# Edge products of a graph network: key matmuls of a group together, alternating between the two partition halves

## The chip, the cores and the metric

One core of a Trainium2 chip runs the whole program; the other cores are idle. The metric is the device time of one execution in microseconds: 7717.17 us before (median of 3 runs, 7714.17 to 7722.68). The engines are TensorE (PE in the profile, with its weight loads as PEld), VectorE (DVE), ScalarE (ACT), GpSimd (POOL) and SyncE (SP).

## The reference, cut to what matters

6250 nodes of 64 features, 200,000 edges sorted by destination. Four layers, each followed by a layer norm. The change touches the first alone, an attention over the edges that end in a node:

```python
src_h = h[src]                                                   # 64 features of the source node
se = jnp.concatenate([src_h, eh], axis=-1)                       # with 64 features of the edge
msg = jax.nn.leaky_relu(se @ W_msg, NEG_SLOPE)
q = jnp.concatenate([qrh, qeh], axis=-1) @ W_q / temp            # 128 further features of the edge
k = se @ W_k
att = jnp.sum(q * k, axis=-1)                                    # then a softmax over each node's edges
```

The other three layers multiply the node features with count matrices (how many edges run from node to node), and need none of the edge products.

## The kernel before, in words

The edges lie as 125 partitions of 1600 edges. A tile is one edge of each partition (125 edges), a group is 8 tiles (`TILES`), and there are 200 groups (`GROUPS`). Because `se @ W` is `h[src] @ W_top + eh @ W_bottom`, the node part is worked out once for all nodes (L1344) and written to DRAM as `node_projections`; for every edge its row of 128 numbers (64 for the message, 64 for the key) is then gathered.

For a group, these things happen:

- SP loads `kf` (64 features of 8 tiles; the first 4 tiles lie on partitions 0 to 63, the other 4 on partitions 64 to 127) and `qf` (128 features of 8 tiles), into one of 4 slots (`RING`), L341 and L342. It waits for `edge_mm` before it overwrites a slot.
- POOL gathers the 8 tiles with 8 indirect DMAs into one of 4 slots of `gat` (`gather`, L479). Ahead of the 8 gathers of group g it copies the indices of group g+1 (L477), and for that it waits until DVE has finished with group g-3 (`edge_v_done`).
- PE (`edge_group`) multiplies. A tile has a "key" matmul (L1359: 64 features against `w_edge`, 128 result columns, message and key parts) and a "query" matmul (L1360: 128 features against `wq`, 64 result columns). All are float32, and each appears as two LDWEIGHTS and two MATMUL in the trace, so a group has 32 MATMUL records. The first 4 tiles (h=0) write PSUM banks 4 and 5, the others (h=1) banks 6 and 7. Every group writes the same four banks, so PE waits for `edge_v_done` of the group before, per half.
- DVE (`edge_group`, L656 to L680) adds the gathered rows to the PSUM values (L672, L673), multiplies with the queries (L675), half by half, and then makes the messages (L678) and the attention value (L680). The gather has to have landed before L672 of the first half.

Between these groups the engines do other jobs, in an order written out by hand. The 200 groups are spread over stages, four groups per iteration:

- Rank stage, groups 0 to 67 (`rank_iter`): behind three of four groups DVE scans 1600 columns three times, and PE adds up a result with 4 matmuls of 400 columns (`add_picked`, L1367; 8 records).
- Histogram stage, groups 68 to 119 (L1397), and then small tables on DVE and PE (L755 to L811) with no group between.
- Look-up stage, groups 120 to 187 (`look_iter`): PE does group 0 of the iteration, then three times a group and two `add_picked` (16 records of 400 columns); DVE makes two look-ups per `add_picked` pair (L696).
- Then DVE and PE turn the lists (L836 to L866, transposes on PE at L1462), with no group between, and groups 188 to 199 follow without other work.

When its 200th group is gathered, POOL begins to deal the edges into slots (`deal`, L528): 30 rows of deals, then 98 gathers (L546, L548) of the sums that DVE has scanned in the meantime (L931). The attention layer ends with these. After them PE builds the count matrices (L1522 to L1530) and multiplies with them (L1549 to L1593).

Of the kernel before, what the change touches and what calls it, by code (L numbers as in the profile page):

```python
# [25 lines left out]
NODES, EDGES, DIM = 6250, 200000, 64  # L26
# [3 lines left out]
ROWS, COLS = 125, EDGES // 125  # L30
TILES = 8
# [31 lines left out]
def gnn_kernel(nc, x, x_t, src, dst, edge_k, edge_q, w_in, w_q, w_out, gamma, beta, w_last, b_last, out):  # L63
# [12 lines left out]
    with ctx:  # L76
        def sem(name):
            return ctx.enter_context(nc.semaphore(name))

        def allocator(stack):  # L80
# [24 lines left out]
        w_edge = sb("w_edge", [LANES, 2 * DIM], F32)  # L105
        wq = sb("wq", [2 * DIM, DIM], F32)
# [72 lines left out]
        kf = feats[:, 0:RING * TILES // 2 * ROWS].rearrange("p (u c) -> p u c", u=RING)  # L179
        qf = feats[:, RING * TILES // 2 * ROWS:RING * TILES // 2 * ROWS * 3].rearrange("p (u c) -> p u c", u=RING)  # L180
# [60 lines left out]
        ps = ctx.enter_context(nc.psum_tensor("ps", [LANES, 8, 512], F32))  # L241
# [13 lines left out]
        gidx_ready, edge_mm, edge_v_done, msg_ready, edge_step = (  # L255
            sem("gidx_ready"), sem("edge_mm"), sem("edge_v_done"), sem("msg_ready"), sem("edge_step"))
# [1074 lines left out]
        def _(pe):  # L1331
# [8 lines left out]
            for q in range(BLOCKS // 4 + 1):  # L1340
                if q >= 2:
                    pe.wait_ge(proj_act, q - 1)
                for b in range(4 * q, min(4 * q + 4, BLOCKS)):
                    m = pe.matmul(ps[:, q % 2, (b - 4 * q) * 2 * DIM:(b - 4 * q + 1) * 2 * DIM], xt[:, b * LANES:(b + 1) * LANES], w_node[:, :], start=True, stop=True)  # L1344
# [4 lines left out]
            def edge_group(i, u, first):  # L1349
                g = RING * i + u  # L1350
                pe.wait_ge(kf_in[u], 16 * (i + 1))
                pe.wait_ge(qf_in[u], 16 * (i + 1))
                for h in range(2):
                    if not (first and u == 0):
                        pe.wait_ge(edge_v_done, g * 2 + h - 1)
                    for c in range(TILES // 2):
                        t = h * (TILES // 2) + c
                        o = ps[0:ROWS, 4 + t // 2, (t % 2) * 3 * DIM:(t % 2 + 1) * 3 * DIM]
                        pe.matmul(o[:, 0:2 * DIM], kf[h * DIM:(h + 1) * DIM, u, c * ROWS:(c + 1) * ROWS], w_edge[h * DIM:(h + 1) * DIM, :], start=True, stop=True)  # L1359
                        m = pe.matmul(o[:, 2 * DIM:3 * DIM], qf[:, u, t * ROWS:(t + 1) * ROWS], wq[:, :], start=True, stop=True)  # L1360
                    m.then_inc(edge_mm, 1)


            def add_picked(s, q, first, base):
# [7 lines left out]
            def rank_iter(i, first):  # L1372
                edge_group(i, 0, first)
                for u in range(STEPS):
                    edge_group(i, u + 1, first)
                    add_picked(i * STEPS + u, u, first and u == 0, 0)

            rank_iter(0, True)
            with pe.Fori(1, RANK_ITERS) as i:
                rank_iter(i, False)  # L1380
            edge_group(RANK_ITERS, 0, False)
            edge_group(RANK_ITERS, 1, False)
            add_picked(BLOCKS - 1, 0, False, 0)
# [74 lines left out]
            for k, t in enumerate((tc, ind[:, :], keep_b[:, :])):  # L1458
# [5 lines left out]
                m = pe.transpose(turned[:, DEAL, 0:ROWS], t[:, COLS - LANES:COLS], ident[0:ROWS, 0:ROWS])  # L1464
# [43 lines left out]
            with pe.Fori(0, ROW_LOOPS) as o:  # L1508
                with pe.If(o * ROW_LOOP < rows):
                    with pe.Fori(0, ROW_LOOP // 2) as j:  # L1510
                        for u in range(2):
                            r = o * ROW_LOOP + j * 2 + u
                            with pe.If(r < rows):
                                pe.wait_ge(keep_ready, r + 1)
                                for g in range(BG):
                                    q = (BG * u + g) % 2
                                    pe.wait_ge(oh_ready, (r + 2) * BG + g + 1)
                                    for l in range(2):
# [4 lines left out]
                                                  start=True, stop=False, skip_group_check=True)  # L1523
                                        pe.matmul(ps[:, first_bank + 1, 0:BGW - 512], keep_diag[:, u, :], cacc[:, l, g * BGW + 512:(g + 1) * BGW],  # L1524
                                                  start=True, stop=False, skip_group_check=True)
                                        for s in range(BG):

                                            m = pe.matmul(ps[:, first_bank + s // 4, (s % 4) * LANES:(s % 4 + 1) * LANES],  # L1528
                                                          oh[:, q, :, 2 * s + 1 - l], oh[:, q, :, 2 * s + l],
                                                          start=False, stop=(s in (3, BG - 1)), skip_group_check=True)  # L1530
# [106 lines left out]
```

## Time and profile before

| | us |
|---|---|
| device time, median of 3 runs | 7717.17 |
| lowest, highest | 7714.17, 7722.68 |
| span of the profiled execution, first to last instruction | 7710.1 |
| PE busy | 5617.6 (73%) |
| DVE busy | 3113.1 (40%) |
| POOL busy | 4807.3 (62%) |

The span is 7.1 us shorter than the median: the time also holds what lies ahead of the first and behind the last instruction. The page of a profile gives busy times, the span in 40 slices of 192.75 us, the DMA queues, the chain of work that ended last, and the costliest groups of instructions. In a row of a group the number behind the `|` is busy time and the mean time of one instruction in ns, then the idle time of that engine just before it and what ended it. "issue" is time in which the engine waited for nothing that the profile shows.

### The profile page before, as it was taken

How to read it: one execution, taken by the hardware profiler on the slowest of the kernel's cores; microseconds unless marked ns; L12 is line 12 of the kernel's file. 1: busy time of each engine (PE TensorE's matmuls, PEld its weight loads, DVE VectorE, ACT ScalarE, POOL GpSimd, SP SyncE). 2: the span in 40 equal slices, each digit the busy share in tenths (PEclk: the TensorE clock that was granted, in tenths of full speed). 3: DMA queues.
4: the chain of work that ended last, by engine and by line, in shares of the span. 5: the costliest groups of instructions: out<-in, count | busy, mean ns of one | idle time of the engine just before them, and what ended most of it. 6: DMA issues, size and time to landing. Idle time of an engine off the chain costs nothing.

```text
span 7710.1 us, 96000 instructions
## 1 busy us (share of the span) xinstructions
PE 5617.6 (73%) x31933; PEld 3828.8 (50%) x31933; DVE 3113.1 (40%) x4971; ACT 852.8 (11%) x1030; POOL 4807.3 (62%) x3815
## 2 busy tenths in 40 slices
PE   1888888988999997000002999888888888777797
PEld 1555556666566665000001555444444444777787
DVE  2555554555333434645524233333343333123212
ACT  0000000000000000000000333333333333000000
POOL 5888888888788886888888888888886000000000
PEclk9666665555677775555555555555555555888897
DMA  3333333434334432233320022345566333666674
GB/s 82 95 104 104 103 101 111 115 113 118 93 113 132 116 111 77 121 123 118 121 65 7 23 55 69 83 126 126 126 126 126 126 126 125 204 213 204 206 251 155
DMA packets 563540, 908.55 MB, mean 118 GB/s; under 512 B 193200, under 2 KB 411984, under 8 KB 558412
## 3 DMA queue, kind: packets, MB, share of 16 engines
q1 hardware_dynamic: 350198, 692.44, 29.8%
q0 software_dynamic: 184288, 110.44, 6.7%
q10 hardware_dynamic: 28990, 104.86, 3.8%
q8 instruction: 34, 0.56, 0.0%
q14 instruction: 30, 0.25, 0.0%
HBM read 556.76 MB, written 348.90 MB: 117 GB/s over the span
## 4 chain that ended last, share of the span: by engine, by line
PE 51%; POOL 29%; issue 10%; DVE 5%; DMA 2%; DVEq 1%; ACT 1%; POOLq 0%; SPq 0%; PEldq 0%
PE ps L1528 18%; POOL rows_mem L479 18%; POOL edge_slots L528 7%; PE ps L1549 7%; PE ps L1522 5%; PE ps L1367 5%; PE ps L1359 4%; PE ps L1360 4%; PE ps L1524 4%; PE ps L1593 2%; PE ps L1552 2%; POOL msg_mem L489 1%; DMA edge_slots<-spay,sidx 1%; DVE oh L1066 1%; POOL agg L546 1%
## 5 line engine op out<-in xcount | busy, mean ns | idle before, releaser
L479 POOL DMA_INDIRECT rows_mem<-node_projections,gidx x1600 | 2270.6, 1419 | 467.4 <-issue 436.8
L528 POOL DMA_INDIRECT edge_slots<-spay,sidx x1563 | 2180.3, 1395 | 459.6 <-issue 456.2
L1528 PE MATMUL ps<-oh 128*128 128x128 f16 x6076 | 1579.0, 414 | 0.0
L1359 PE MATMUL ps<-w_edge,feats 64*125 64x128 f32 x3200 | 1124.9, 447 | 249.1 <-DVE rows_mem L675 230.4
L1528 PEld LDWEIGHTS ps<-oh 128*128 128x128 f16 x6076 | 901.5, 148 | 758.1 <-issue 374.1
L1360 PE MATMUL ps<-wq,feats 128*125 128x64 f32 x3200 | 989.6, 406 | 0.0
L1283 ACT ACTIVATE node_mem<-ps 128x896 f16<-128x896 f32 x868 | 796.0, 917 | 1536.4 <-PE ps L1528 1535.0
L1359 PEld LDWEIGHTS ps<-w_edge,feats 64*125 64x125 f32 x3200 | 696.5, 270 | 476.1 <-issue 173.8
L1066 DVE TENSOR_TENSOR oh<-pay,lanes_rep 128x1792 f16<-128x1792 f16 x434 | 470.6, 1094 | 1015.7 <-PE ps L1528 1015.7
L1360 PEld LDWEIGHTS ps<-wq,feats 128*125 128x125 f32 x3200 | 708.1, 277 | 317.0 <-issue 265.2
L1522 PE MATMUL ps<-node_mem,keep_diag 128*128 128x512 f16 x868 | 526.8, 607 | 335.7 <-DVE oh L1066 335.7
L672 DVE TENSOR_TENSOR rows_mem<-ps,rows_mem 125x256 f32<-125x256 f32 x400 | 169.3, 423 | 1403.0 <-PE ps L1360 737.9
L1549 PE MATMUL ps<-feats_now,big 128*128 128x128 f16 x9604 | 576.7, 222 | 144.2 <-DVE feats_now L1096 132.5
L1549 PEld LDWEIGHTS ps<-feats_now,big 128*128 128x128 fp8e4 x9604 | 557.1, 99 | 163.7 <-issue 158.6
L1367 PE MATMUL ps<-picked,ident 125*125 125x400 f32 x1176 | 608.6, 685 | 11.0 <-DVE picked L689 10.9
L1479 PE MATMUL ps<-ident,seg 125*65 125x125 f32 x1 | 0.5, 471 | 834.3 <-DVEq L951 834.3
L1077 DVE TENSOR_SCALAR cacc<-node_mem 128x1792 fp8e4<-128x1792 f16 x343 | 375.7, 1120 | 350.0 <-ACT node_mem L1283 346.4
L1524 PE MATMUL ps<-node_mem,keep_diag 128*128 128x384 f16 x868 | 457.5, 527 | 0.0
L1367 PEld LDWEIGHTS ps<-picked,ident 125*125 125x125 f32 x1176 | 303.6, 268 | 253.5 <-issue 174.0
L1479 PEld LDWEIGHTS ps<-ident,seg 125*65 125x65 f32 x1 | 0.2, 183 | 834.4 <-DVEq L951 834.4
L931 DVE TENSOR_TENSOR_SCAN seg<-keep_on,seg 125x80 f32<-125x80 f32 x1300 | 356.7, 361 | 0.1
L1096 DVE COPY feats_now<-mem_a 128x129 f16 (+1 forms) x490 | 96.0, 199 | 591.9 <-PE ps L1549 471.2
(292 smaller groups left out, 3403.4 us busy)
## 6 DMA issues: line engine op xcount, KB each, us to landing
counts<-node_mem SPq DMA_DIRECT2D x343, 448.0 KB, 2.9
feats<-in_edge_q SPq DMA_DIRECT2D x200, 500.0 KB, 4.5
big<-capped_counts SPq DMA_DIRECT2D x245, 400.0 KB, 3.8
big<-capped_counts SPq DMA_DIRECT2D x245, 384.0 KB, 3.7
capped_counts<-cacc SPq DMA_DIRECT2D x343, 224.0 KB, 3.5
messages<-msg_mem ACTq DMA_DIRECT2D x200, 253.9 KB
seg<-messages SPq DMA_DIRECT2D x20, 2539.1 KB
running_sums<-seg ACTq DMA_DIRECT2D x20, 2539.1 KB
```

What stands on the lines that cost most here:

```text
L479: gp.indirect_dma_start(gat[:, u, j, :], None, table, bass.IndirectOffsetOnAxis(ap=gidx[:, u, j:j + 1], axis=0), bounds_check=last_node, o ...
L528: gp.indirect_dma_start(slots, bass.IndirectOffsetOnAxis(ap=sidx[0:m, u, c:c + 1], axis=0), spay[0:m, u, c, :], None, bounds_check=last_sl ...
L1066: v.tensor_tensor(oh[:, q, :, :], pay[:, u, g * BG:(g + 1) * BG, :].rearrange("p s k -> p (s k)").unsqueeze(1).to_broadcast([LANES, LANES, ...
L1077: v.tensor_scalar(cacc8[:, :, cols], cacc[:, :, cols], CAP, None, ALU.min, saturate=False).then_inc(conv_ready, 1)
L1283: sc.activation(cacc[:, l, g * BGW:(g + 1) * BGW], ps[:, 4 * q + 2 * l:4 * q + 2 * l + 2, :].rearrange("p k c -> p (k c)")[:, 0:BGW], ACT. ...
L1359: pe.matmul(o[:, 0:2 * DIM], kf[h * DIM:(h + 1) * DIM, u, c * ROWS:(c + 1) * ROWS], w_edge[h * DIM:(h + 1) * DIM, :], start=True, stop=True)
L1360: m = pe.matmul(o[:, 2 * DIM:3 * DIM], qf[:, u, t * ROWS:(t + 1) * ROWS], wq[:, :], start=True, stop=True)
L1367: m = pe.matmul(ps[0:ROWS, k, 0:COLS // 4], ident[0:ROWS, 0:ROWS], picked[:, q, k * (COLS // 4):(k + 1) * (COLS // 4)], start=first, stop= ...
L1522: pe.matmul(ps[:, first_bank, :], keep_diag[:, u, :], cacc[:, l, g * BGW:g * BGW + 512], start=True, stop=False, skip_group_check=True)
L1524: pe.matmul(ps[:, first_bank + 1, 0:BGW - 512], keep_diag[:, u, :], cacc[:, l, g * BGW + 512:(g + 1) * BGW], start=True, stop=False, skip_ ...
L1528: m = pe.matmul(ps[:, first_bank + s // 4, (s % 4) * LANES:(s % 4 + 1) * LANES], oh[:, q, :, 2 * s + 1 - l], oh[:, q, :, 2 * s + l], start ...
L1549: m = pe.matmul(ps[:, s // 4, (s % 4) * LANES:(s % 4 + 1) * LANES], tile, feats_now[:, u, 0:2 * DIM], start=(first and s % 4 == 0), stop=F ...
```

## The change

Before, a group's matmuls run tile by tile: key, query, key, query, with the first four tiles ahead of the last four. Now a group's matmuls run in three blocks: the 4 queries of the first half, all 8 keys, and the 4 queries of the second half. The keys alternate between tile c of the first half (partitions 0 to 63, banks 4 and 5) and tile c of the second half (partitions 64 to 127, banks 6 and 7). The wait for the first half of the group before stands ahead of the first queries, the wait for its second half ahead of the keys. The first `edge_mm` is raised by the last key, the second by the last query. The number of matmuls, their operands and their results are the same.

```diff
-                for h in range(2):
-                    if not (first and u == 0):
-                        pe.wait_ge(edge_v_done, g * 2 + h - 1)
+                def out_of(h, c):
+                    t = h * (TILES // 2) + c
+                    return ps[0:ROWS, 4 + t // 2, (t % 2) * 3 * DIM:(t % 2 + 1) * 3 * DIM]
+
+                def queries(h):
                     for c in range(TILES // 2):
                         t = h * (TILES // 2) + c
-                        o = ps[0:ROWS, 4 + t // 2, (t % 2) * 3 * DIM:(t % 2 + 1) * 3 * DIM]
-                        pe.matmul(o[:, 0:2 * DIM], kf[h * DIM:(h + 1) * DIM, u, c * ROWS:(c + 1) * ROWS], w_edge[h * DIM:(h + 1) * DIM, :], start=True, stop=True)
-                        m = pe.matmul(o[:, 2 * DIM:3 * DIM], qf[:, u, t * ROWS:(t + 1) * ROWS], wq[:, :], start=True, stop=True)
-                    m.then_inc(edge_mm, 1)
+                        m = pe.matmul(out_of(h, c)[:, 2 * DIM:3 * DIM], qf[:, u, t * ROWS:(t + 1) * ROWS], wq[:, :], start=True, stop=True)
+                    return m
+
+                if not (first and u == 0):
+                    pe.wait_ge(edge_v_done, g * 2 - 1)
+                queries(0)
+                if not (first and u == 0):
+                    pe.wait_ge(edge_v_done, g * 2)
+                for c in range(TILES // 2):
+                    for h in range(2):
+                        m = pe.matmul(out_of(h, c)[:, 0:2 * DIM], kf[h * DIM:(h + 1) * DIM, u, c * ROWS:(c + 1) * ROWS], w_edge[h * DIM:(h + 1) * DIM, :], start=True, stop=True)
+                m.then_inc(edge_mm, 1)
+                queries(1).then_inc(edge_mm, 1)
```

## Rows read from the trace of the kernel before

**Rows 1.** The page: the chain of work by engine.

```profile
PE 51%; POOL 29%; issue 10%; DVE 5%; DMA 2%; DVEq 1%; ACT 1%; POOLq 0%; SPq 0%; PEldq 0%
```

**Rows 2.** Waits (us in total, times, longest) from 100 to 700, rank stage.

```profile
DVE rows_mem L672 <- DMA rows_mem<-node_projections,gidx: 211.2, 33, 9.8
```

**Rows 3.** Waits from 1200 to 1900, histogram stage.

```profile
DVE rows_mem L672 <- DMA rows_mem<-node_projections,gidx: 182.5, 38, 9.3
```

**Rows 4.** Chain of work by line, from 2100 to 2800, look-up stage.

```profile
by line: PE ps L1367 37.3%; PE ps L1359 33.4%; PE ps L1360 29.4%
```

**Rows 5.** POOL's waits from 1950 to 2890, then from 2890 to 2950.

```profile
POOL gidx L477 <- DVE rows_mem L675: 25.3, 11, 16.7
...
POOL rows_mem L479 <- DVE rows_mem L675: 2.7, 9, 0.3
...
POOL gidx L477 <- DVE rows_mem L675: 33.1, 1, 33.1
```

**Rows 6.** Windows of L479: us, POOL busy (records), granted clock, DMA share, GB/s.

```profile
2400.00:2878.00 478.00, 380.24 (x286) 0.70 0.41 119
```

**Rows 7.** Groups by line and shape, 1960 to 2890.

```profile
L479 POOL DMA_INDIRECT rows_mem<-node_projections,gidx x541 | 723.0, 1336 | 159.4 <-issue 152.2 <-POOL gidx L477 4.5 <-DVE rows_mem L675 2.7
```

**Rows 8.** Timeline of PE: start us, us, instruction (count), in one iteration.

```profile
2163.42 6.84 PE L1367 MATMUL ps<-picked,ident 125*125 125x400 f32 x16
...
2170.97 0.48 PE L1359 MATMUL ps<-w_edge,feats 64*125 64x128 f32 x2
...
2171.74 0.48 PE L1359 MATMUL ps<-w_edge,feats 64*125 64x128 f32 x2
...
2190.60 0.79 PE L1359 MATMUL ps<-w_edge,feats 64*125 64x128 f32 x2
...
2202.40 7.82 PE L1367 MATMUL ps<-picked,ident 125*125 125x400 f32 x16
...
2218.06 1.64 PE L1367 MATMUL ps<-picked,ident 125*125 125x400 f32 x2
```

**Rows 9.** Timeline of the weight loads, from 2190.5 on; idle time before in brackets.

```profile
2191.32 0.49 PEld L1360 LDWEIGHTS ps<-wq,feats 128*125 128x125 f32 x2 [0.23 <-issue]
2191.93 0.28 PEld L1359 LDWEIGHTS ps<-w_edge,feats 64*125 64x125 f32 x1
```

**Rows 10.** Timeline, float32 matmuls of one shape in a row, at two other places.

```profile
59.61 8.95 PE L1344 MATMUL ps<-w_node,feats 64*128 64x128 f32 x41
4109.59 1.96 PE L1498 MATMUL ps<-wo,zt 64*128 64x64 f32 x8 [0.68 <-ACT zt L1258]
```

**Rows 11.** Timeline of the weight loads of L1367 from 2176.9, and of its matmuls from 2180.6.

```profile
2177.11 0.33 PEld L1367 LDWEIGHTS ps<-picked,ident 125*125 125x125 f32 x1 [0.33 <-issue]
2177.77 0.33 PEld L1367 LDWEIGHTS ps<-picked,ident 125*125 125x125 f32 x1 [0.33 <-issue]
...
2180.36 1.84 PE L1367 MATMUL ps<-picked,ident 125*125 125x400 f32 x5
```

**Rows 12.** Windows of PE: us, busy (records), granted clock, DMA share, GB/s.

```profile
2166.00:2176.40 10.40, 10.40 (x46) 0.99 0.39 117
...
2186.40:2206.90 20.50, 20.50 (x57) 0.50 0.41 123
```

**Rows 13.** Timeline of POOL and DVE where no group runs.

```profile
1974.88 0.48 POOL L477 COPY gidx<-mem_b 125x8 int32 x1 [16.71 <-DVE rows_mem L675]
...
2878.83 0.42 DVE L675 TENSOR_TENSOR rows_mem<-rows_mem,ps 125x256 f32<-125x256 f32 x1
2928.78 0.42 DVE L675 TENSOR_TENSOR rows_mem<-rows_mem,ps 125x256 f32<-125x256 f32 x1
2929.37 0.47 POOL L477 COPY gidx<-mem_b 125x8 int32 x1 [33.08 <-DVE rows_mem L675]
```

**Rows 14.** Timeline of POOL, last gather, and first instruction after the 98 gathers.

```profile
3042.93 1.26 POOL L479 DMA_INDIRECT rows_mem<-node_projections,gidx  x1 [0.30 <-issue]
4094.14 1.02 POOL L528 DMA_INDIRECT edge_slots<-spay,sidx  x1 [0.30 <-issue]
```

## The prediction

> **What bounds the kernel now.** I read the chain of waits first, then the waits stage by stage, then the timeline of the engine that the chain names. Over the whole program the chain is PE 51% and POOL 29% [rows 1]. A change of the edge matmuls can count only in the first 3000 us, so the stages there are to be told apart. In the rank stage DVE's first addition waits for the gather, 211.2 us in 600 [rows 2]; in the histogram stage too, 182.5 us in 700 [rows 3]. POOL never waits there for anything that the edge work makes. So POOL's gathers set the pace, and faster matmuls are worth nothing in those 120 groups. In the look-up stage the chain is all PE: L1367 37.3%, L1359 33.4%, L1360 29.4% [rows 4]. That looks like 63% of 915 us that the change could shorten. The decisive view is the next one: what does POOL do meanwhile? In that same stage it waits for DVE only 25.3 and 2.7 us, and 16.7 us of this is one wait at the table bubble ahead of the stage; then there is one wait of 33.1 us behind it [rows 5]. PE is the bound by a hair: POOL is the next, right behind.
>
> POOL's own pace: 286 gathers in 478 us with hardly a wait [rows 6] is 1.671 us a gather, 13.4 us a group, 53.5 us an iteration of four groups. PE's pace is read from one iteration of its timeline, from one burst of L1367 to the same burst of the next, 2163.42 to 2218.06: 54.6 us [rows 8]. So at most 1.1 us of 54.6 can be won per iteration before POOL takes over, and its exact sum is its waits.
>
> **PE's part, step by step.** At the lower clock (granted 0.50, that is 1.2 GHz [rows 12]) a key takes from 2190.60 to 2191.32 = 0.72 us [rows 8, 9], a query from 2191.32 to 2191.93 = 0.61 us [rows 9], so a group of 8 pairs 10.6 us. At the higher clock (2.4 GHz) a pair takes 2171.74 - 2170.97 = 0.77 us [rows 8], a group 6.2 us. The weight loads show where this goes: ahead of a query's load PEld is idle 0.23 us though nothing holds it [rows 9]. It sits out the end of the key ahead of it. Where float32 matmuls of one shape follow each other this gap is absent: 41 records of 64x128 in 8.95 us, 0.218 each, and 8 records of 64x64 in 1.96 us, 0.22 each without the last one's tail [rows 10]; two records make a matmul, 0.44 us. (I take both rows as 1.2 GHz: L1367's 400 columns need 2177.77 - 2177.11 = 0.66 us there and (1.84 - 0.50)/4 = 0.34 us at 2.4 GHz [rows 11], which is 0.84 ns a column at full clock, 0.11 us for 128 columns, half of the 0.218.) The change leaves two seams between shapes in a group instead of sixteen.
>
> - Queries, 8 in two blocks: 0.61 to 0.44 us, saving 1.4 us a group at the lower clock.
> - Keys, 8 in a row: 0.72 to 0.44 if the alternation of partition halves costs nothing, saving 2.2 us; nothing if each change of half costs what a change of shape does; and more than 2.2 if the two halves run beside each other, at best 8 x 0.22 = 1.8 us for all eight. No row shows two neighbours on different halves. I take 0.44, the nearest row, since the wait is there tied to the change of shape.
> - The two seams stay, 0.3 us together (0.61 - 0.44 and 0.72 - 0.44 make 0.45; I take two thirds). A group is then 16 x 0.44 + 0.3 = 7.3 us at 1.2 GHz (bounds 5.3 and 9.4), and in proportion 4.2 at 2.4 GHz.
>
> An iteration has three bursts of L1367, of 6.8 to 7.8 us [rows 8], some 22 us; 32.6 are left for its four groups, 8.2 each, between the 6.2 and 10.6 of the two levels. With 7.3/10.6 of that they take 22.5, so 44.5 us an iteration instead of 54.6; 51 if only the queries gain (9.4/10.6). Both are under POOL's 53.5.
>
> The Trainium skill, "TensorEngine Tiling (Array Packing)", Key Properties, says that changing the tiling mode, but not just the tile, drains TensorE; the idle 0.23 us at the seam agrees, and by that rule the alternating keys are free of it. "TensorE: Matmul & The Clock Gate", Part 3, would have the keys on different row groups run at the same time; a group would then be near the 5.3 us of the bound above, and the end of the sum below would not move, because POOL's pace is reached before.
>
> **What it is worth: POOL's waits.** The work of POOL ends at 4094.14, when the 98 gathers behind the deals are issued, and these follow its last edge gather of 3042.93 [rows 14]. Everything behind that shifts with POOL as long as DVE's scans shift too; they start from the same last gather. So the gain is the sum of the waits that POOL loses:
>
> - In the look-up stage 25.3 - 16.7 + 2.7 = 11.3 us [rows 5]: all gone, since PE gets ahead by 9 us an iteration.
> - The 16.7 us at 1974.88 [rows 13]: POOL waits there for the first group behind the tables, on PE at 1.2 GHz. That group takes 7.3 instead of 10.6: 3.3 us less, 13.4 left.
> - The 33.1 us at 2929.37 [rows 13] is a matter of the lead. DVE ends group 187 at 2879.2 and group 188 at 2929.2, 50 us later. POOL may in that time gather three groups, 188 to 190, and had begun 188 long before 2879, as the ring was full behind a slow PE. With PE ahead of the gathers, DVE ends group 187 some 5 us after POOL starts on 188. Three groups at 13.4 last 40 us, so POOL comes to its wait 35 us behind DVE's 187. Group 188 is done 3.3 us earlier for the faster matmuls and up to 4 us for the shorter tail of L1367, at about 44 us. 44 - 35 = 9 us are left, 24 us gone. The catching up needs a lead of some 40 us to be worked off; at 9 us an iteration this takes 5 of 17 iterations, at 2.5 (queries alone) 16, just within the stage.
>
> Sum: 11.3 + 3.3 + 24 = 39 us. On the span of 7710.1 it gives 7671; with the 7.1 us outside it, 7678, the median of 7717.2 less 39 (-0.5%).
>
> **What costs nothing, and by which cover.** The first `edge_mm` comes later: DVE's half 0 waits for 4 queries and 8 keys, about 5.4 us at 1.2 GHz by the rows above, where it now waits for 4 pairs, 5.3 us. DVE's three steps of half 0 (1.3 us) then lie beside the last 4 queries (1.8 us). The wait for the second half ahead of the keys stands behind 4 queries (1.8 us, 1.0 at 2.4 GHz) and needs DVE's half 1 (1.3 us) and the signal: a stall of up to 0.5 us where two groups follow without other work, once per look-up iteration, 17 x 0.5 = 8 us of PE that POOL's pace covers. Queued behind it are the keys and then L1367, on which DVE's L696 waits in turn; if the cover were gone it would cost these 8 us. SP's slot reuse waits for the second `edge_mm`, which doesn't come later. In the rank and histogram stages PE has idle time under POOL and gets more.
>
> One part moves with the phase: a gather takes 1.26 us undisturbed but 1.336 in the mean, (1.336 - 1.26) x 541 = 41 us in the stage [rows 7]. I take the surplus for collisions with DVE's work, L696 above all, the one addition to the groups in this stage, and that will come at other moments. I keep the 41, and give it 15 us either way.
>
> **The rivals.**
>
> *A: the change of partition half costs a seam.* Speaks for it: a second set of weights each time, and no row of it; against it: the seam in the rows goes with the shape. Iteration 51 us, POOL-bound all the same, but the lead is worked off late: 11.3 and 1.2 are won and perhaps 17 of the 24, 30 us, 7687.
>
> *B: PE catches up on the mean but not at the end.* In an iteration PE does group u+1 (7.3) and then a burst (7.1) before it is ready again: 14.4 us against POOL's 13.4, with the slack all in the one group without a burst. If the last group is late, the ring is full again at the bubble and 33.1 us stay: 11.3 + 3.3 = 15 us gained, 7702. For it: the order of the stage; against it: 44.5 or even 51 is under 53.5.
>
> *C: nothing.* Keys lose what queries gain: 7717. It takes 0.9 us a key instead of 0.72 (8 x 0.17 lost for 1.4 won), or a PE that saves less than the 1.1 us an iteration.
>
> *D, the other side: the clock.* The bursts of L1367 lift the clock: granted 0.99 from 2166.0, 2.6 us behind a burst's start, 0.50 from 2186.4 [rows 8, 12]. A PE that waits for gathers, or does denser short work, may be granted less. At 1.2 GHz throughout an iteration is 4 x 7.3 + 48 x 0.66 = 61 us, 6.3 above now: 17 x 6.3 = 107 us slower, 7824. It decides from the point where an iteration passes 54.6: (54.6 - 44.5)/(61 - 44.5) = 61% of the work that is now at 2.4 GHz. Against it: the clock rises behind each burst, also when the work before it ran at 1.2 GHz, and a late PE has no pauses. The Trainium skill, "TensorE: Matmul & The Clock Gate", HAM oscillation, warns of idle gaps between bursts of matmuls; with the loss above as the worst of it, it is part of this rival.
>
> **How the numbers follow.** Forecast 0.60 (own range 7664 to 7692: the 15 us of the phase), A 0.13, B 0.10, C 0.07, D 0.08, and 0.02 for more than 55 us gained. A measurement of this kernel tells no change from one of about 0.2%, 15 us. Faster: 0.60 + 0.13 + 0.02, half of B's 0.10 less a little for A's tail = 0.78. Same: C and half of B, with A's tail, 0.14. Slower: D, 0.08. The range from 7660 to 7704 takes in the forecast, A and most of B.
>
> **What would show it.** Right: in 2000 to 2880 DVE's L672 waits for the gather instead of L1360; POOL's waits in the stage are about 0, the one behind it near 9 us; queries 0.44 us apart at 1.2 GHz; the last gather near 3004. Wrong: L1367 more often at 0.66 us a record (D); the long wait of L477 still above 25 us (B); keys still 0.7 us apart (A). The forecast falls if POOL's gathers themselves get longer with L696.

## The result, and the profile after

The changed kernel takes 7644.95 us (median of 4 runs, 7634.34 to 7650.16) against 7719.93 us before (4 runs, 7714.17 to 7724.94): ratio 0.9906, 95% interval 0.9892 to 0.992, 72 us less. The forecast was 39 us less, with 7660 as the low end of the range. The direction was right; the size was too small by almost half, and this section and the next ask where the other 30 us come from.

The page of the changed kernel: busy times, busy tenths and granted clock in 40 slices, and the chain.

```profile
PE 4708.3 (62%) x31933; PEld 3319.3 (43%) x31933; DVE 3104.5 (41%) x4971; ACT 852.8 (11%) x1030; POOL 4783.3 (63%) x3815
...
PE   1555555555776772000003999988888888777797
...
POOL 5888888888788888888878888888886000000000
PEclk9766665555776775555555555555555555888897
...
PE 39%; POOL 38%; issue 12%; DVE 5%; DMA 2%; DVEq 2%; ACT 1%; POOLq 0%; SPq 0%; PEldq 0%
```

PE has 909 us less busy time (5617.6 before) for the same 31933 records, and the time is 62 us shorter in the profiled pair (spans 7710.1 and 7648.3). The chain says the same: PE 51% became 39%, POOL 29% became 38% [rows 1].

The chain by line, from 2100 to 2800 of the changed kernel, in the look-up stage:

```profile
by line: POOL rows_mem L479 78.6%; issue 18.9%; POOL gidx L477 1.6%; POOLq L477 0.4%; POOLq L476 0.3%; POOLq L473 0.2%; POOLq L496 0.2%
```

Before, the same stretch was PE alone [rows 4]. And its waits (us in total, times, longest) in that stretch, then POOL's from 1950 to 2890:

```profile
DVE rows_mem L672 <- DMA rows_mem<-node_projections,gidx: 417.7, 53, 10.1
...
POOL gidx L477 <- DVE rows_mem L675: 17.2, 2, 11.8
```

DVE now waits for gathers, never for a key or a query. POOL's waits for DVE were 25.3 + 2.7 + 33.1 us [rows 5]; 17.2 are left (and one of 0.3), in two waits of 11.8 and 5.4 us, one at each place where no group runs. The second stands in the timeline of POOL, beside the end of the edge gathers and of the 98 later ones:

```profile
2860.73 0.48 POOL L477 COPY gidx<-mem_b 125x8 int32 x1 [5.37 <-DVE rows_mem L675]
...
2973.86 1.26 POOL L479 DMA_INDIRECT rows_mem<-node_projections,gidx  x1 [0.30 <-issue]
...
4036.74 1.02 POOL L528 DMA_INDIRECT edge_slots<-spay,sidx  x1 [0.30 <-issue]
```

The last gather starts at 2973.86, where it was 3042.93, 69.1 us earlier; the deal behind the 98 gathers starts at 4036.74, where it was 4094.14, 57.4 us earlier [rows 13, 14]. So 12 us of the 69 were lost again in the deals between; the end of the span is 61.8 us earlier.

The timeline of PE shows what a group costs now. First the histogram stage at 1.2 GHz (granted clock 0.50 from 1500 to 1510), then one group of the look-up stage between two bursts of L1378, at 2.4 GHz (granted 1.00 from 2053.5 to 2057.1); an x16 row is the 8 keys, an x8 row 4 queries:

```profile
1503.12 1.94 PE L1360 MATMUL ps<-wq,feats 128*125 128x64 f32 x8 [6.20 <-DVE rows_mem L675]
1504.98 2.07 PE L1370 MATMUL ps<-w_edge,feats 64*125 64x128 f32 x16
1506.99 1.94 PE L1360 MATMUL ps<-wq,feats 128*125 128x64 f32 x8
1508.86 1.59 PE L1408 MATMUL ps<-oh_mem 125*49 125x49 f16 x32
...
2045.82 7.89 PE L1378 MATMUL ps<-picked,ident 125*125 125x400 f32 x16
2053.54 0.98 PE L1360 MATMUL ps<-wq,feats 128*125 128x64 f32 x8
2054.53 1.14 PE L1370 MATMUL ps<-w_edge,feats 64*125 64x128 f32 x16
2055.60 1.08 PE L1360 MATMUL ps<-wq,feats 128*125 128x64 f32 x8
2057.15 5.64 PE L1378 MATMUL ps<-picked,ident 125*125 125x400 f32 x16 [0.47 <-DVE picked L696]
```

From start to start a group takes 1508.86 - 1503.12 = 5.74 us at 1.2 GHz; it took 10.6. Eight keys take 2.01 us, 0.25 each where a key took 0.72 [rows 8, 9]. At 2.4 GHz the 8 keys take 1.07 us and 4 queries 0.99.

### The profile page after: what moved, and what is told of

Same layout as the page of the kernel before. It is cut to its first block, busy times and chain, and to the rows that moved or that the text cites. A ratio compares the mean times of both kernels' runs of the same rounds, so it can differ in the third digit from the quotient of the medians.

```text
span 7648.3 us, 96000 instructions
## 1 busy us (share of the span) xinstructions
PE 4708.3 (62%) x31933; PEld 3319.3 (43%) x31933; DVE 3104.5 (41%) x4971; ACT 852.8 (11%) x1030; POOL 4783.3 (63%) x3815
## 4 chain that ended last, share of the span: by engine, by line
PE 39%; POOL 38%; issue 12%; DVE 5%; DMA 2%; DVEq 2%; ACT 1%; POOLq 0%; SPq 0%; PEldq 0%
POOL rows_mem L479 27%; PE ps L1539 18%; POOL edge_slots L528 7%; PE ps L1560 7%; PE ps L1533 5%; PE ps L1535 4%; PE ps L1604 2%; PE ps L1563 2%; DMA edge_slots<-spay,sidx 2%; POOL msg_mem L489 1%; DVE oh L1066 1%; POOL agg L546 1%; PE ps L1509 1%; POOL agg_in L548 1%; DVEq L1061 1%
## 5 line engine op out<-in xcount | busy, mean ns | idle before, releaser
L479 POOL DMA_INDIRECT rows_mem<-node_projections,gidx x1600 | 2260.7, 1413 | 464.9 <-issue 429.2
L1360 PE MATMUL ps<-wq,feats 128*125 128x64 f32 x3200 | 661.7, 375 | 789.2 <-DVE rows_mem L675 770.5
L1360 PEld LDWEIGHTS ps<-wq,feats 128*125 128x125 f32 x3200 | 596.9, 281 | 909.6 <-DVE rows_mem L675 639.8
L1066 DVE TENSOR_TENSOR oh<-pay,lanes_rep 128x1792 f16<-128x1792 f16 x434 | 470.7, 1094 | 1016.4 <-PE ps L1539 1012.3
L1378 PE MATMUL ps<-picked,ident 125*125 125x400 f32 x1176 | 590.6, 668 | 218.2 <-DVE picked L689 209.1
L672 DVE TENSOR_TENSOR rows_mem<-ps,rows_mem 125x256 f32<-125x256 f32 x400 | 168.2, 420 | 1365.2 <-DMA rows_mem<-node_projections,gidx 1346.6
L1378 PEld LDWEIGHTS ps<-picked,ident 125*125 125x125 f32 x1176 | 292.8, 259 | 458.8 <-DVE picked L689 217.3
L1370 PE MATMUL ps<-w_edge,feats 64*125 64x128 f32 x3200 | 359.7, 390 | 2.1
L931 DVE TENSOR_TENSOR_SCAN seg<-keep_on,seg 125x80 f32<-125x80 f32 x1300 | 356.6, 355 | 0.1
```

The source lines that it names most:

```text
L479: gp.indirect_dma_start(gat[:, u, j, :], None, table, bass.IndirectOffsetOnAxis(ap=gidx[:, u, j:j + 1], axis=0), bounds_check=last_node, o ...
L1066: v.tensor_tensor(oh[:, q, :, :], pay[:, u, g * BG:(g + 1) * BG, :].rearrange("p s k -> p (s k)").unsqueeze(1).to_broadcast([LANES, LANES, ...
L1360: m = pe.matmul(out_of(h, c)[:, 2 * DIM:3 * DIM], qf[:, u, t * ROWS:(t + 1) * ROWS], wq[:, :], start=True, stop=True)
L1370: m = pe.matmul(out_of(h, c)[:, 0:2 * DIM], kf[h * DIM:(h + 1) * DIM, u, c * ROWS:(c + 1) * ROWS], w_edge[h * DIM:(h + 1) * DIM, :], start ...
L1378: m = pe.matmul(ps[0:ROWS, k, 0:COLS // 4], ident[0:ROWS, 0:ROWS], picked[:, q, k * (COLS // 4):(k + 1) * (COLS // 4)], start=first, stop= ...
```

## The experiments

All run on one chip after another with the kernel before beside them; each ratio is to that. Two theories stand against each other. Theory 1 is the one of the prediction: PE counts only through POOL's waits, and how long POOL's own instructions take is chance. Theory 2: DVE's work collides with POOL's gathers and index copies (an instruction of POOL takes longer while one of DVE runs), and the change moves DVE's work to other moments, so POOL's own instructions get shorter, also where POOL never waits.

**The change again.**

> The changed kernel once more, beside the kernel before on the chip of the following runs. 0.9906 of before as first measured; both theories: between 0.989 and 0.993.

7638.79 us (4 runs) against 7708.52 us (19 runs): 0.9913 (0.9897 to 0.993), 67 us. The last gather starts at 2980.78, 62 us earlier than in the trace of before. So the gain is 67 to 72 us. Single executions of one kernel differ by 19 us here, by up to 30 us in the runs below.

**The new order in one part of the stages alone.** The old order is put back in one part:

```diff
+                if old_order[0]:
+                    for h in range(2):
+                        if not (first and u == 0):
+                            pe.wait_ge(edge_v_done, g * 2 + h - 1)
...
+                    return
...
+            old_order[0] = False     # ahead of look_iters(CARRY_AT, BLOCKS): look_new; True there: early_new
```

> The new order only from group 120 on (look-up stage and the rest), the old one in rank and histogram stages. Theory 1 (PE counts only where POOL waits for it, and phases of DVE against POOL are luck): all of the change's gain, 7645 +- 8 us. Theory 2 (DVE's work collides with POOL's gathers and index copies at other moments, also in the stages where POOL never waits, and this gave the 15 us which the last-gather times show before group 120): 7660 us, with mean index copies (L477) of 0.31 us in the histogram stage as before, not 0.20.

> The new order only in groups 0 to 119, the old one from the look-up stage on. Theory 1: nothing gained, 7720 us, since POOL waited for nothing there. Theory 2: the group 120 copy starts 15 us earlier than before, 7705 us, index copies of the histogram stage 0.20 us.

The new order from group 120 on alone: 7649.78 us against 7706.6, 0.9925 (0.9908 to 0.9942), 58 us. In groups 0 to 119 alone: 7686.35 us, 0.9976 (0.9965 to 0.9988), 18 us (20 by the medians). Together about 76, the whole effect. So the rank and histogram stages, which I had put down with nothing, give a gain that is clear of its interval. look_new alone doesn't decide: its 7649.78 us lies in the range of theory 1 (with a kernel before that was 13 us faster there than in the first measurement), its interval overlaps the change's, and only by its index copies (0.31 us, as theory 2 said) is it told apart. early_new does: theory 1 had nothing there, theory 2 15 us. POOL's groups, histogram stage from 1200 to 1900, first with the order of before (look_new), then with the new one (early_new):

```profile
L479 POOL DMA_INDIRECT rows_mem<-node_projections,gidx x411 | 565.1, 1375 | 119.1 <-issue 109.4 <-POOL gidx L477 9.7
L477 POOL COPY gidx<-mem_b 125x8 int32 x52 | 16.1, 310 | 0.6
```

```profile
L479 POOL DMA_INDIRECT rows_mem<-node_projections,gidx x414 | 569.4, 1375 | 120.1 <-issue 110.6 <-POOL gidx L477 9.5
L477 POOL COPY gidx<-mem_b 125x8 int32 x51 | 10.0, 196 | 0.6
```

The mean index copy is 310 ns with the old order and 196 with the new; the gathers have the same mean. The kernel before has 13 long copies among the 52 of the stage, and each of the 13 lies beside an L703 of DVE. One of them, in the timeline of before:

```profile
1504.63 0.42 DVE L672 TENSOR_TENSOR rows_mem<-ps,rows_mem 125x256 f32<-125x256 f32 x1 [3.99 <-PE ps L1360]
...
1506.96 1.78 DVE L703 TENSOR_TENSOR oh_mem<-dblk,iota 125x1568 f16<-125x1568 f32 x1
...
1508.65 1.78 DVE L703 TENSOR_TENSOR oh_mem<-sblk,iota 125x1568 f16<-125x1568 f32 x1
...
1509.88 0.60 POOL L477 COPY gidx<-mem_b 125x8 int32 x1
```

Between the two halves of a group DVE waits 3.99 us for PE, so its L703 comes late enough to meet the next copy. This is so behind one group of four; with the change the pair of L703 starts 5.6 to 5.8 us behind a copy (medians of the four groups of an iteration), lasts 3.5 us, and is over before the next. These copies are 6 us of the 18 that early_new gains. In its trace the gathers of the rank stage take another 9 us less (835.3 against 844.6 us).

The look-up stage, 1990 to 2800, shows it too, at before and at the change:

```profile
L479 POOL DMA_INDIRECT rows_mem<-node_projections,gidx x480 | 641.7, 1337 | 141.3 <-issue 134.5 <-POOL gidx L477 4.1 <-DVE rows_mem L675 2.7
L477 POOL COPY gidx<-mem_b 125x8 int32 x60 | 20.7, 345 | 7.8 <-DVE rows_mem L675 7.2
```

```profile
L479 POOL DMA_INDIRECT rows_mem<-node_projections,gidx x494 | 655.6, 1327 | 143.2 <-issue 131.7 <-POOL gidx L477 11.5
L477 POOL COPY gidx<-mem_b 125x8 int32 x62 | 12.2, 198 | 0.6
```

Copies of 345 ns became 198. Of the 68 of the stage 21 were long, 10 beside L696 and 11 beside L678 and L680; 2 are with the change. One of the long ones, in the timeline of before:

```profile
2165.99 1.42 DVE L696 TENSOR_SCALAR picked<-sblk,iota,carry 125x1600 f32<-125x1600 f16 x1
...
2166.63 0.82 POOL L477 COPY gidx<-mem_b 125x8 int32 x1
```

The copy lies within L696 and takes 0.82 us, not 0.20. With the slow PE, DVE's first addition to a group (L672) started 7.2 to 22.1 us behind the end of its last gather in the look-up stage, at whatever point of POOL's round that was; with the fast PE it starts 2.1 to 5.1 us behind it (median 2.3), right behind the landing. The index copy is then past, and L696 is in most cases over before the next.

**Grouped, not alternating.** The two loops over the keys are exchanged:

```diff
-                for c in range(TILES // 2):
-                    for h in range(2):
+                for h in range(2):
+                    for c in range(TILES // 2):
                         m = pe.matmul(out_of(h, c)[:, 0:2 * DIM], ...
```

> 4 queries, 4 keys of the lower half, 4 keys of the upper half, 4 queries: grouped but not alternating. If the two halves run at the same time only when neighbours alternate, the 8 keys take 8 x 0.43 = 3.4 us at 1.2 GHz (1.9 with the change) and a group 7.3 us (5.75); a look-up iteration 44 us is still under POOL's 53, so the time is within 10 us of the change's, 7645 to 7655. If PE still counted after the change: 17 iterations x 6 us = 100 us slower.

7652.21 us, 0.9924 (0.9907 to 0.994): 58 us. The changed kernel was not on that chip in those rounds; by the ratios it is 8 to 14 us faster, and the intervals overlap. The timeline of blocks of PE at 1.2 GHz:

```profile
1512.51 1.94 PE L1360 MATMUL ps<-wq,feats 128*125 128x64 f32 x8 [4.84 <-DVE rows_mem L675]
1514.38 3.08 PE L1370 MATMUL ps<-w_edge,feats 64*125 64x128 f32 x16
1517.40 1.94 PE L1360 MATMUL ps<-wq,feats 128*125 128x64 f32 x8
```

Eight keys take 3.02 us in blocks and 2.01 alternating. So of the 5.7 us that they took before, 2.7 go with the seams and another 1.0 with the alternation. The alternation is not needed for most of the gain, and PE's speed doesn't limit without it: PE waits 4.84 us ahead of this group, 6.20 us with the alternation.

But the trace of blocks is not that of the change: the 416 gathers of the histogram stage take 592.0 us, where they took 570.1 and 572.8 in the two traces of the change, and the last gather starts at 3000.34, 20 to 26 us later. POOL waits for nothing there either; the groups on PE are 1 us longer, and the pair of L703 starts 5.7 to 6.5 us behind a copy (medians) in place of 5.6 to 5.8. So a shift of DVE's work by less than 1 us seems to cost 20 us of gathers. This rests on one trace and agrees with the run that moves L703 alone, below.

**A quarter of the edge work.** Behind the first four groups, tile 0 of each half only, for keys and queries; the kernel leaves out the other products, so its attention is incomplete.

> Leaves out three of four tiles' key and query matmuls in all groups but the first four (attention and messages are then not the reference's), so PE has a quarter of the edge work. The floor of everything that faster edge matmuls can give. If POOL's own pace is all that is left after the change: 7640 +- 8 us, at most 9 us less for the two places where POOL still waits (11.8 and 5.4 us). If PE still held something: 7600 us or less.

7640.92 us, 0.9915 (0.9898 to 0.9931), the same as the changed kernel (0.9906 and 0.9913). With a quarter of the matmuls no time is gained: PE holds nothing after the change. POOL still waits 11.3 and 5.0 us at the two places without groups.

**DVE's one-hots made twice** (L703, the first copy overwritten by the second, with PE's `hist_ready` counted to 4 a step):

```diff
+                    n_hot += 1
+                    v.wait_ge(hist_ready, 4 * k + n_hot)
+                    v.tensor_tensor(one_hot[:, q, :, :], ...
```

> The changed kernel with each of the two one-hot writes (L703) of the histogram stage done twice: DVE has 3.6 us more a group there, and still waits for gathers. Theory 2 (DVE work collides with POOL's gathers): POOL's gathers of the stage, 570 us busy for 416 of them and 45 us above the undisturbed 1.26 us, get 20 to 60 us longer, and the time with them. Theory 1 (POOL's pace is its own): no change, within 8 us of the changed kernel.

7699.9 us (10 runs), 0.999 (0.998 to 0.9999): 61 us slower than the change on the same chip (7638.79). DVE still had time to spare there: it waited 125 us for gathers, 40 times, from 1200 to 1950. POOL waited for nothing of DVE. POOL's groups from 1200 to 1900:

```profile
L479 POOL DMA_INDIRECT rows_mem<-node_projections,gidx x393 | 572.6, 1457 | 114.0 <-issue 104.8 <-POOL gidx L477 9.1
L477 POOL COPY gidx<-mem_b 125x8 int32 x49 | 15.2, 311 | 0.5
```

The mean of all 416 gathers of the stage is 1454 ns against 1370 of the changed kernel, and the 416 gathers and 52 copies are together 41 us longer (621 against 580 us). This settles that DVE's work costs POOL time. It doesn't account for all of the 61 us: against the trace of after_again (58 us shorter) the last gather is 32 us later, the deals up to the last of the 98 gathers take 10 us more, and 15 us lie behind them, where the edit changes nothing. These 25 us stay unexplained.

**The same work at another moment.** Behind three of four groups of the histogram stage DVE waits for PE's next group before it makes the one-hots:

```diff
                     edge_group(i, u, False)
+                    if u < RING - 1:
+                        v.wait_ge(edge_mm, (RING * i + u + 2) * 2)
                     histogram((i - HIST_AT) * RING + u, u % 2)
```

> The changed kernel, but behind three of four groups of the histogram stage DVE waits until PE has done the next group's matmuls before it makes the one-hots (L703). The same work, some 6 us later, where it meets POOL's index copy, which comes about 11 us behind a gather's landing. Theory 2: the long index copies of the histogram stage come back (0.30 us in the mean as with the kernel before, 0.196 with the change), gathers may move by some us either way, the time within 15 us of the changed kernel. Theory 1: copies stay at 0.196 us.

7663.95 us (6 runs), 0.9945 (0.9931 to 0.9959), 25 to 30 us slower than the change by the ratios. The expectation named the wrong instruction: the copies are hardly longer (223 ns), the gathers are, 1431 ns in the mean. L703 came 4.6 us ahead of an index copy (median), and its pair of 3.5 us was over by then. The timelines of late_hot, then of the change, show a gather beside a pair of L703:

```profile
1408.39 1.79 DVE L703 TENSOR_TENSOR oh_mem<-dblk,iota 125x1568 f16<-125x1568 f32 x1 [3.78 <-PE ps L1362]
1408.58 2.74 POOL L479 DMA_INDIRECT rows_mem<-node_projections,gidx  x1 [0.30 <-issue]
1410.10 1.78 DVE L703 TENSOR_TENSOR oh_mem<-sblk,iota 125x1568 f16<-125x1568 f32 x1
1411.62 1.40 POOL L479 DMA_INDIRECT rows_mem<-node_projections,gidx  x1 [0.30 <-issue]
```

```profile
1411.37 1.78 DVE L703 TENSOR_TENSOR oh_mem<-dblk,iota 125x1568 f16<-125x1568 f32 x1
1412.38 1.89 POOL L479 DMA_INDIRECT rows_mem<-node_projections,gidx  x1 [0.30 <-issue]
1413.07 1.78 DVE L703 TENSOR_TENSOR oh_mem<-sblk,iota 125x1568 f16<-125x1568 f32 x1
1414.58 1.40 POOL L479 DMA_INDIRECT rows_mem<-node_projections,gidx  x1 [0.30 <-issue]
```

Both gathers end 0.5 to 0.6 us ahead of the end of the second L703. The one that began 0.2 us behind the start of the first L703 lasts 2.74 us, the one that began 1.0 us behind it 1.89 us, undisturbed ones 1.26, as the last gather above. The work is the same; what counts is where in a gather it starts. The stage's gathers are 594 us, not 570, and the time follows. So moving DVE's work can cost as well as save. The expectation that the time stays within 15 us missed too.

**DVE's order exchanged**, histogram ahead of the group's additions.

> The changed kernel, but DVE does each histogram's one-hot writes (L703) ahead of the group's additions and no longer behind them: the same work at other moments, PE's order untouched. Theory 2 (when DVE's work falls decides how long POOL's gathers and index copies last): gather and copy time of groups 68 to 119 change from the 581 us of the changed kernel by 5 to 25 us either way, since DVE now does L703 while it would wait for the gather. Theory 1: 581 us stays within 2.

7644.86 us, 0.9923 (0.9907 to 0.994), gathers and copies of the stage 581.8 us against 580.3: no change. The experiment was badly chosen: in a loop, "one-hots, then group" and "group, then one-hots" are the same sequence but for its first and last step, so L703 falls where it fell. It says nothing on either theory.

**A float16 list for the comparison.**

> The changed kernel with the one-hot comparison (L703) against a float16 lane list in place of the float32 one, same values. All operands are then float16, as in L1066, where 1792 columns take 1.09 us (L703: 1568 in 1.78). If L703 falls to about 1.0 us, DVE has 1.6 us less a group; theory 2: half or more of the 41 us lost to L703 in the stage comes back, 20 to 30 us faster than the changed kernel; theory 1: nothing.

7636.7 us, 0.9914 (0.9897 to 0.993), and L703 still takes 1.78 us, so there was nothing for the theories to differ on. That all operands have 16 bits didn't make it as fast as L1066.

**Gathered rows of 256 bytes.** The table and its rows in float16, with the new order and with the old one.

```diff
-    table = nc.dram_tensor("node_projections", [PADDED, 2 * DIM], F32, kind="Internal").ap()
+    table = nc.dram_tensor("node_projections", [PADDED, 2 * DIM], F16, kind="Internal").ap()
```

> The changed kernel with the node projections and their gathered rows in float16 (256 bytes a row where it was 512). If a gather's time on POOL depends on the bytes of a row, 1.26 us comes near the 1.00 us of the 260-byte rows at L546: 1600 x 0.2 = 300 us less at most, about 150 to 200 once PE or DVE take over in the look-up stage. If it depends on the count of rows alone (125): no change of the pace, within 10 us.

> The kernel before with the same float16 rows. If gathers get faster, PE with the old order (54.6 us a look-up iteration, 10.6 us a group at 1.2 GHz) is the bound in the look-up stage: gain of 100 us or less there, and the new order would be worth 150 us or more in place of 75. If they don't, 7710 to 7720, as before.

7632.19 us, 0.9905 (0.9888 to 0.9921) with the new order, 7702.76 us, 0.9996 (0.9987 to 1.0006) with the old: the undisturbed gather is 1.26 us still, so the bytes of a row don't set it, and no other bound came up. With the new order the gathers of the rank stage take 854.8 us (839.1 with float32), those of the histogram stage 552.5 (570.1): no theory had forecast the sign of either. 7632 is the lowest median of the study, 7 us under the change beside it, but the intervals overlap; no version is shown to beat the changed kernel. These two are also a further pair for the change itself: 0.9905 against 0.9996.

## Why the prediction was right or wrong

The steps against the traces. The columns are sums over POOL's records up to the last gather, before and after, from the profiled execution of each:

| term | forecast | measured | before, after |
|---|---|---|---|
| waits in the look-up stage (8.6 + 2.7) | -11.3 | -11.0 | 11.3, 0.3 |
| wait behind the tables | -3.3 | -4.9 | 16.7, 11.8 |
| wait behind the look-up stage | -24 | -27.7 | 33.1, 5.4 |
| index copies L477, 199 | 0 (not in the sum) | -14.5 | 55.3, 40.8 |
| gathers L479, 1600 | 0, with 15 either way | -9.8 | 2270.6, 2260.7 |
| last gather | -39 | -69.1 | 3042.93, 2973.86 |
| from its start to the deal behind the 98 gathers | 0 | +11.7 | 1051.2, 1062.9 |

- **What bounds the kernel** was right: 1.1 us an iteration to POOL's pace, and PE held nothing after the change (the run with a quarter of the work).
- **The waits** were right: -38.6 forecast, -43.6 measured. The wait of 33.1 us kept 5.4 where I had 9.
- **The cost of keys and queries** was within its bounds (5.3 to 9.4 us a group) but at their low end: 5.74 us at 1.2 GHz for a forecast of 7.3. A query is (1504.98 - 1503.12) / 4 = 0.47 us from start to start (0.44 forecast, without the seam), but a key is 0.25 us for 0.44, since neighbours on different partition halves do run beside each other; in blocks a key is 0.38. (The upper bound adds up to 9.3 by its own terms, 8 x 0.72 + 8 x 0.44, not 9.4.) By the Trainium skill, "TensorE: Matmul & The Clock Gate", Part 3, matmuls on distinct row groups overlap, and the 2.01 us against 3.02 us for eight keys agree; two halves gave a factor of 1.5 here. The Trainium skill, "TensorEngine Tiling (Array Packing)", Key Properties, has a drain for a change of mode but not of tile: the 5.7 us of the keys before, 3.0 in blocks and 2.0 alternating agree with that as well. That PE gets faster still than POOL's pace gave nothing by itself (light), as forecast; the 1 us a group between blocks and the change came with 20 us of gathers, which wasn't.
- **The step that failed** is the one at the end of the costs, "One part moves with the phase", and with it "faster matmuls are worth nothing in those 120 groups": they are worth 18 us (early_new). I had seen that gathers are longer beside DVE's work and gave it 15 us of either sign in the look-up stage alone. The index copies I had left out of the sum altogether (they stood as 13 to 23 us a stage in the trace, 196 ns undisturbed), and they got shorter in the histogram stage too (16.1 to 10.2 us; 22.5 to 14.0 in the look-up stage). Terms: 14.5 us copies, 9.8 us gathers; of the 30 us between forecast and last gather these are 24, the waits another 5. The copies are the firm part: all 200 together take 55.5 and 50.4 us in the two traces with the old order (before, f16_before), 46.5 in dup_hist, and 40.3 to 41.8 in the eight others with the new order throughout. The gathers are not: in the second trace of the change (after_again) they took 2268.0 us, 2.6 less than before, with the copies 14.7 and the waits 44 less, together the 62 us by which its last gather is earlier. So theory 2 holds in that collisions set part of POOL's pace; that they get fewer is shown for the copies alone. The gathers of the histogram stage went from 572.4 us before to between 552.5 and 594.2 in the variants that leave the amount of DVE's work as it is.
- **The rest.** The median moved by 72 (75 by the plain medians), the span of the profiled pair by 62. The span of before lies 1.8 us inside its own execution, as all other traces show, not 7.1; so the profiled execution of before was 8 us under the median of 7719.93, and that of the change 5 us above its own; with these the 62 are the 75. The 12 us lost in the deals are within the spread of executions: from the end of the last gather to the last of the 98 the thirteen traces take between 1041 and 1061 us, the two of the changed kernel 1061.3 and 1048.5, that of before 1049.6. The deals are stretched beside DVE's scans (L931), 0.98 us undisturbed and 7 to 8 us in the mean beside them; this was read, not tested.
- **The rivals.** A (a seam for each change of half), B (the lead is not worked off), C and D (the clock) didn't come. On the clock: granted 0.72 from 2000 to 2880 after the change and 0.71 before, though PE now idles 29% of that stretch; the pauses between a group and the gathers, such as 9.46 us ahead of 2145.50, didn't keep the bursts of L1378 from lifting it.

What is left open: why the 544 gathers of the rank stage got shorter, where DVE waits for gathers before and after. They took 844.6 us before and 849.3 with the old order in look_new, and 835.3 to 844.4 in the nine float32 traces with the new order there (839.1 and 841.5 in the two of the change), so the direction is likely real. With float16 rows it is the other way, 847.5 with the old order and 854.8 with the new. No run tests it.

## What to carry to other kernels

When a change makes a non-critical engine faster, its followers run at other moments. If one of them shares something with the engine that sets the pace, the pace changes, and that doesn't show in any wait: compare the mean duration of the pacing engine's instructions with their undisturbed minimum, stage by stage, and count small helpers (here a copy of 0.2 us) too. The sign isn't given: late_hot and, by its trace, blocks lost some 20 us by a shift of DVE's work. And where an engine is 100% busy, first read how long the next one waits for it: those waits, not its busy time, were two thirds of the gain.

## What the runs showed of the hardware

- Float32 matmuls of alternating shape (64 and 128 partitions) cost a key 0.72 us and a query 0.61 at 1.2 GHz; of one shape in a row 0.38 and 0.47; keys alternating between the lower and the upper 64 partitions 0.25.
- An indirect DMA on POOL, 1.26 us, and a copy, 0.20 us, last longer beside some DVE instructions: a pair of L703 (two SBUF inputs, 1568 columns) made the gather 1.89 to 2.74 us by the moment of its start (the two shown), an L696 made a copy 0.82 us. Gathers beside L672 and L673 alone, or with L675, stayed at 1.26 to 1.28 us in all the traces of before and after. The Trainium skill, "GPSIMD Engine Reference", Key points, says that POOL shares its SBUF interfaces with VectorE, which collide in a 2-port mode or with two SBUF inputs. L703, L678 and the scan L686 have two SBUF inputs, and that agrees; L672 has one in PSUM, and no gather was long beside it alone. L696 has one input tensor, in SBUF, and gathers beside it alone took 1.38 to 2.09 us before; whether it ran in a 2-port mode no run here shows.
- The undisturbed time of a gather on POOL, 1.26 us, didn't change with rows of 256 bytes in place of 512.
